# Dividing the probabilities of a cross-attention step on two engines: ScalarE takes the second head, GpSimd keeps the first

### What is the reference?

```python
q = (text_hidden @ Wq).reshape(B, T_text, N_HEADS, HEAD_DIM).transpose(0, 2, 1, 3)   # 16 heads of 128
k = (vision_tokens @ Wk).reshape(B, T_vis, N_KV_HEADS, HEAD_DIM).transpose(0, 2, 1, 3)  # 8 kv heads
v = (vision_tokens @ Wv).reshape(B, T_vis, N_KV_HEADS, HEAD_DIM).transpose(0, 2, 1, 3)
k = jnp.repeat(k, GROUPS, axis=1); v = jnp.repeat(v, GROUPS, axis=1)
scores = jnp.einsum('bhtd,bhsd->bhts', q, k) / scale
attn = jax.nn.softmax(jnp.where(mask, scores, -jnp.inf), axis=-1)
out = jnp.einsum('bhts,bhsd->bhtd', attn, v)
return out.transpose(0, 2, 1, 3).reshape(B, T_text, N_HEADS * HEAD_DIM) @ Wo
```

### What was edited?

The division of head 1 leaves the GpSimd queue. ScalarE does it instead, as a Copy with the inverse as its scale, behind the K fill of the same step and ahead of `out(i - 2)`. The semaphore `normed` becomes one per head, and TensorE's transposes wait for the one of their head.

```diff
-        total_ready, inv_ready, normed, probsT_ready = sem("total"), sem("inv_ready"), sem("normed"), sem("probsT")
+        total_ready, inv_ready, probsT_ready = sem("total"), sem("inv_ready"), sem("probsT")
+        normed = [sem(f"normed{h}") for h in range(2)]
...
-                    for h in range(2):
-                        n = 2 * i + h
-                        m = n % 4
-                        pool.wait_ge(inv_ready, n + 1)
-                        pool.tensor_scalar(probs[0:T, m, 0:SE], probs[0:T, m, 0:SE], inv[:, m:m + 1], None,
-                                           ALU.mult).then_inc(normed, 1)
+                    m = 2 * i % 4
+                    pool.wait_ge(inv_ready, 2 * i + 1)
+                    pool.tensor_scalar(probs[0:T, m, 0:SE], probs[0:T, m, 0:SE], inv[:, m:m + 1], None,
+                                       ALU.mult).then_inc(normed[0], 1)
...
+                def norm_second(i):
+                    m = (2 * i + 1) % 4
+                    act.wait_ge(inv_ready, 2 * i + 2)
+                    act.activation(probs[0:T, m, 0:SE], probs[0:T, m, 0:SE], ACT.Copy, scale=inv[:, m:m + 1]) \
+                        .then_inc(normed[1], 1)
...
                     exps(i)
                     for f in early_fills(i):
                         fill(f)
+                    norm_second(i)
                     if i >= 2:
                         out(i - 2)
...
-                        pe.wait_ge(normed, n + 1)
+                        pe.wait_ge(normed[h], i + 1)
```

### Where does the old version spend its time?

The page is one execution under the profiler, slowest core; times in us unless marked ns, Lnnn a source line. Parts: engine busy times, 40 slices in busy tenths (PEclk is TensorE's granted clock), DMA queues, the critical chain, the costliest instruction groups (busy, mean ns, idle before and its releaser), DMA issues. The chain is left out here.

```text
span 2616.6 us, 45419 instructions
## 1 busy us (share of the span) xinstructions
PE 2451.6 (94%) x14878; PEld 2231.8 (85%) x14878; DVE 1759.5 (67%) x4953; ACT 1262.5 (48%) x3220; POOL 1050.3 (40%) x1475
## 2 busy tenths in 40 slices
PE   5999999689999999999999989999999999999598
PEld 5888888578998989899898979999999999898476
DVE  6878887375756666565757576666757576666676
ACT  4555554364545445454545454554545454545311
POOL 3433443043434334343434343444435343434354
PEclk9999999799999999999999999999999999999799
DMA  7221223331211212122222121111111111110543
GB/s 243 73 68 57 69 67 100 110 108 53 76 64 54 68 62 77 50 72 64 72 88 62 60 69 49 58 57 38 56 56 59 48 46 56 50 35 29 185 153 122
DMA packets 98213, 195.09 MB, mean 75 GB/s; under 512 B 19696, under 2 KB 50128, under 8 KB 97728
## 3 DMA queue, kind: packets, MB, share of 16 engines
q1 hardware_dynamic: 92192, 163.68, 19.7%
q0 software_dynamic: 5600, 18.41, 2.1%
q10 hardware_dynamic: 224, 10.49, 1.2%
HBM read 127.21 MB, written 75.81 MB: 78 GB/s over the span
## 5 line engine op out<-in xcount | busy, mean ns | idle before, releaser
L1242 POOL TENSOR_SCALAR x_probs<-x_probs,x_inv 112x376 f32<-112x376 f32 x512 | 634.5, 1250 | 190.3 <-DVE x_inv L1450 190.3
L1302 ACT ACTIVATE x_probs<-x_probs,x_bias 112x376 f32<-112x376 f32 x512 | 308.4, 603 | 423.1 <-POOL x_bias L1236 423.0
L1236 POOL TENSOR_SCALAR x_bias<-x_top 112x1 f32<-112x1 f32 x512 | 124.0, 242 | 957.3 <-DVE x_top L1422 957.0
L1570 PE MATMUL x_ps_f<-x_xT,x_wq 128*128 128x448 f32 x1536 | 344.4, 374 | 12.3 <-DVE x_ctxT L1400 5.8
L1584 PE MATMUL x_ps_r<-x_wo,x_oT 128*128 128x512 f32 x1344 | 343.8, 392 | 1.4 <-DVE x_wo L1355 1.4
L1521 PEld LDWEIGHTS x_ps_o<-x_pT,x_v 128*128 128x128 f32 (+1 forms) x2304 | 294.9, 191 | 30.4 <-DVE x_pT L1429 12.7
L1570 PEld LDWEIGHTS x_ps_f<-x_xT,x_wq 128*128 128x128 f32 x1536 | 283.0, 190 | 44.0 <-DVE x_v L1400 8.8
L1521 PE MATMUL x_ps_s<-x_kT,x_qT 128*112 128x376 f32 x1536 | 312.0, 338 | 3.0 <-DVE x_top L1422 3.0
L1521 PE MATMUL x_ps_f<-x_ctxT,x_wk 128*128 128x376 f32 x1536 | 308.3, 337 | 2.5 <-DVE x_kT L1400 1.3
L1521 PE MATMUL x_ps_f<-x_wv,x_ctxT 128*128 128x512 f32 (+1 forms) x1152 | 304.6, 402 | 4.8 <-DVE x_kT L1400 4.8
L1521 PE MATMUL x_ps_o<-x_pT,x_v 128*128 128x224 f32 (+1 forms) x2304 | 298.9, 274 | 8.4 <-DVE x_pT L1429 8.4
(11 more groups left out here) (205 smaller groups left out, 3825.7 us busy)
## 6 DMA issues: line engine op xcount, KB each, us to landing
x_ctxs<-x_ctxT SPq DMA_DIRECT2D x32, 752.0 KB, 4.1
x_ctxT<-x_ctxs SPq DMA_DIRECT2D x32, 752.0 KB, 4.3
x_xT<-h2T SPq DMA_DIRECT2D x16, 896.0 KB
room<-in_ctx_dram SPq DMA_DIRECT2D x32, 256.0 KB
m_wn<-in_L_ffn_W_dram SPq DMA_DIRECT2D x32, 256.0 KB
x2r<-sums SPq DMA_DIRECT2D x28, 257.5 KB, 3.3
w_xa<-in_x_dram SPq DMA_DIRECT2D x32, 224.0 KB, 3.9
w_xr<-in_x_dram SPq DMA_DIRECT2D x32, 224.0 KB, 3.1
```

What stands on the lines that cost most here:

```text
L1236: pool.tensor_scalar(bias[:, m:m + 1], top[:, m:m + 1], -0.1 * NEG, -SCALE, ALU.max, ALU.mult) \
L1242: pool.tensor_scalar(probs[0:T, m, 0:SE], probs[0:T, m, 0:SE], inv[:, m:m + 1], None, ALU.mult).then_inc(normed, 1)
L1302: act.activation(probs[0:T, m, 0:SE], probs[0:T, m, 0:SE], ACT.Exp, bias=bias[:, m:m + 1], scale=SCALE, accum_out=total[:, m:m + 1]).then_ ...
L1570: last = pe.matmul(out[:, 0:T4], wq[:, a, c, n * D:(n + 1) * D], xT[:, b_, c, :], start=c == 0 and (a, b_) == PASSES[0], stop=c == KC - 1 ...
```

### How fast was the old version?

| what | value |
|---|---|
| time, median of 3 (lowest to highest) | 2617.39 us (2616.61 to 2623.79) |
| profiled execution: time, span | 2618.37 us, 2616.6 us |
| PE busy | 2451.6 us (94%) |
| DVE busy | 1759.5 us (67%) |
| ACT busy | 1262.5 us (48%) |
| POOL busy | 1050.3 us (40%) |
| cross-attention steps | about 520 to 2420 us of the span |

### Faster or slower?

Slower: a run takes 0.68% more time than it did.

The change makes the kernel slower: 2636.2 us median (2634.45 to 2638.48, 4 runs) against 2618.23 us (2616.61 to 2623.79, 4 runs), 18.0 us more, ratio 1.0068 with a 95% interval of 1.0056 to 1.0081. The forecast was 2621 us, range 2615 to 2633 us.

A forecast was written before the change was run, and what follows sets the result against it. TensorE was taken to set the pace in the cross-attention, with the divisions off its path. Between 11 and 24 short steps at 0.3 us gave 3 to 7 us, taken as 4: from 2617.4 to 2621 us, range 2615 to 2633.

The forecast's parts named there:

- The main cause: ScalarE's queue, between K eviction and output eviction: the Copy's new place can cost, some 130 to 140 us more ScalarE work.
- Taking work off GpSimd buys nothing: Cross-attention: 1.25 us less GpSimd work per step, about 320 us over 256 steps, buys nothing directly.
- About 0.3 us of the delay come through in each short step: Short steps: VectorE's half starts about 0.25 us behind ScalarE's end, so about 0.3 of the 0.55 us reach TensorE.
- The number of steps: Between 11 and 24 short steps at 0.3 us give 3 to 7 us; 4 us taken.
- In a long step the delay vanishes: Long steps: ScalarE waits for TensorE after the output eviction anyway, so the 0.55 us vanish.
- The Copy's length: ScalarE's Copy on the 112x376 tile: estimated 0.5 to 0.55 us, against 603 ns for the exp.
- The rival: Copy also delays evictions in 50 medium-length steps by 0.4 us: about 2637 us; slower by over 0.3% had chance 0.28.

### Why was the prediction wrong?

**The main cause, which the forecast named and priced too low.** The division of the second head (611 ns, 0.52 us until the next instruction starts, and 0.14 us of waiting for its inverse) was put into ScalarE's queue ahead of the evictions of the output and of the transposed probabilities, on which TensorE's next product depends. They came 0.66 us later. The kernel went from 2618.2 to 2636.2 us. With an in-place Copy of the same tile at the same place in ScalarE's queue and both divisions left on GpSimd, the kernel took 2635.9 us against 2618.7 us; with the division moved to the end of ScalarE's step it took 2617.3 us. That is the cause shown from both sides. With a Copy of only 8 columns in that place, which keeps the wait for the inverse, it took 2622.5 us against 2618.7 us. The Trainium skill, in "Perfetto Trace Analysis", section "Tensor Engine Instruction (MATMUL, LD_WEIGHTS)", says that ScalarE, VectorE and GpSimd are strict FIFO; the traces here agree: in one short step of the kernel after the product with V had ended at 2021.95 us, and ScalarE evicted it at 2024.27 us, behind the division, while VectorE stood 0.35 us for that eviction.

**"Taking work off GpSimd buys nothing": right.** The transposes had 0.0 us idle before them, before and after. With nobody dividing the second head the kernel took 2618.5 us against 2618.7 us.

**"About 0.3 us of the delay come through in each short step": the term that was mis-sized.** A short step is one without output-projection or query work; there are three in each of eight places. The 24 lost 11.8 us, 0.49 us each, and the 15 of them that ran at full clock in both traces 0.44 us each, not 0.3 us. Two things are in this. First, the forecast added 0.55 us to ScalarE's queue, "with little or no stall for the inverse", and it was 0.66 us. The stall can be read in the kernel before: the inverse of the second head starts there at 2010.65 us and takes 0.16 us, so it is ready at 2010.81 us, while ScalarE is free for its next instruction at 2010.70 us.

```profile
2008.22 0.54 DVE L1422 CUSTOM_DVE_ANT_0 x_probs<-x_ps_s,x_mrow 112x376 f32<-112x376 f32 x1
...
2010.65 0.16 DVE L1450 RECIPROCAL x_inv<-x_total 112x1 f32<-112x1 f32 x1
...
2012.87 0.54 DVE L1422 CUSTOM_DVE_ANT_0 x_probs<-x_ps_s,x_mrow 112x376 f32<-112x376 f32 x1
```

Less the slack of 0.25 us between ScalarE and VectorE, 0.66 us leave 0.41 us. Second, the forecast looked at one step, as if every step began afresh. But in a short step the engines run in a loop: VectorE's half of the transposed probabilities, then the mask of the next step, GpSimd's bias, ScalarE's exp, K eviction, output eviction, and the probabilities again. Before the change that loop already took longer than TensorE's own work: from the mask at 2008.22 us to the mask at 2012.87 us it is 4.65 us, while TensorE went from one step's scores to the next in 4.4 us. The change made it 5.08 us, 0.43 us more, and what one step is late the next one inherits: in the second half the three of a place lose about 0.65, 0.2 and 0.7 us, in the first half at full clock 0.0, 0.0 and 1.0 us. With the division ahead of the evictions in those 24 steps alone the kernel took 2631.1 us against 2619.2 us, with a part of that due to a lower granted clock; there the first of the three lost nothing in the last three places, so its 0.65 us come from the step ahead.

**The number of steps: too few were counted.** The forecast took 4 us out of a range of 3 to 7 us, that is 13 steps at 0.3 us, because the product had been seen waiting 11 times. A step that had not waited before was not safe: it had less slack than the 0.66 us, or passed its delay on to the next. All 24 belonged in the sum; at 0.44 us they give 10.6 us.

**"In a long step the delay vanishes": true of most, and failed in some ten of 232.** Seven long steps of the second half lost 0.42 to 0.54 us each, 3.3 us in all. There ScalarE does wait for TensorE before the next eviction, as the forecast said, but VectorE does not: behind its late half of the output stand the addition of the output tile, the row statistics (in the second half only), and then the V eviction, whose bank the query product needs. Here is that step in the kernel before, from the timeline:

```profile
2043.96 0.38 DVE L1438 TENSOR_TENSOR x_oT<-x_ps_o,x_oT 128x224 fp32r<-128x224 f32 x1
2044.26 0.68 DVE L1405 TENSOR_TENSOR sums<-x_ps_r,sums 128x512 f32<-128x512 f32 x1
...
2044.98 0.69 DVE L1365 BATCH_NORM_STATS2 x_st<-sums 128x6 f32<-128x512 f32 x1
...
2045.80 0.66 DVE L1400 TENSOR_TENSOR x_v<-x_ps_f,x_v 128x512 fp32r<-128x512 f32 x1
...
2046.52 2.71 PE L1570 MATMUL x_ps_f<-x_xT,x_wq 128*128 128x448 f32 x12 [0.27 <-DVE x_v L1400]
```

And in the kernel after:

```profile
2057.71 0.39 DVE L1444 TENSOR_TENSOR x_oT<-x_ps_o,x_oT 128x224 fp32r<-128x224 f32 x1 [0.35 <-ACT x_oT L1293]
2058.02 0.68 DVE L1411 TENSOR_TENSOR sums<-x_ps_r,sums 128x512 f32<-128x512 f32 x1
...
2058.74 0.69 DVE L1371 BATCH_NORM_STATS2 x_st<-sums 128x6 f32<-128x512 f32 x1
...
2059.57 1.37 DVE L1406 TENSOR_TENSOR x_v<-x_ps_f,x_v 128x512 fp32r<-128x512 f32 x2
...
2060.28 2.71 PE L1576 MATMUL x_ps_f<-x_xT,x_wq 128*128 128x448 f32 x12 [0.70 <-DVE x_v L1406]
```

VectorE has no idle time between these instructions but the new 0.35 us, and TensorE's wait goes from 0.27 to 0.70 us. With the division one place later, behind the output's eviction, these steps lost nothing, while the kernel still took 2631.6 us against 2619.2 us, for the short steps and others where the division now stood ahead of the context's evictions.

**The Copy's length.** The estimate was 0.5 to 0.55 us; it took 611 ns. A Copy with a fixed scale took 519 ns, so 92 ns are the price of a scale read from a tile. The Trainium skill, "ScalarE: Activation LUTs", section "What ACT_TABLE_LOAD costs", gives 186 ns + 0.833 ns per element with immediates and about 93 ns more for each pointer operand, 499 and 592 ns for 376 elements; the trace agrees within 20 ns. The estimate of the length was not what failed: the next instruction starts 0.52 us behind the Copy's start. The wait of 0.14 us ahead of it was the part left out.

**The rival.** The forecast's strongest way to the slow side gave 2637 us. Its direction was right, and that its time came out is luck: not 50 medium steps at 0.4 us, but 24 short ones at 0.49 us, 7 query steps with 3.3 us, and 2.9 us scattered over the rest. Of that rest 2.2 us lie in three steps near ScalarE's splits of new weights; which instruction passes the delay on there was not isolated.

**The granted clock: in neither the forecast nor the rival.** In the kernel after it fell to 0.50 for 3.4 us in steps 9, 71, 123 and 137, where the trace of the kernel before has 1.00; before had 6.8 us of it in steps 6 and 7. From the places that ran at full clock in both, about 2 of the 18 us are put down to it, an estimate. Ahead of the fall in step 71 TensorE had stood 2.00 us for VectorE's half of the K fill; in the kernel before it stood 2.02 us at the same point, and the clock stayed at 1.00. So the added delay does not explain that fall. Step 123 lost 0.5 to 0.6 us in every trace in which the clock fell there or in the step ahead, also with nobody dividing the second head, and 0.0 us with the division at the end of the step, where it did not fall. Whether the change makes such stretches more frequent is open.

### What carries over to other kernels?

An engine that is idle for half of the time is not free where the new work stands: ask what stands behind it in the queue, and who waits for that. The same 156 us of ScalarE work cost 18 us ahead of the evictions and nothing behind them, where the engine waits for its next input anyway. Ask also when the new work's own input is ready: an inverse that comes 0.11 us after the engine is free holds back all that stands behind it. And measure slack step by step, along every engine's queue in the path: a low total of waits only says that few steps are over the edge, not how far the others are from it, and where steps form a loop a delay is inherited and not absorbed. Before a lag is put down to the change, compare the granted clock of the two traces stretch by stretch.

### What did the runs show of the hardware?

A ScalarE Copy of 112x376 float32 took 611 ns with its scale from a tile and 519 ns with a fixed one; of 112x8 it took 209 ns. The next instruction in the queue started about 0.1 us before the recorded end of each (0.52, 0.43 and 0.12 us after its start), so a recorded duration overstates what an added instruction takes from a busy ScalarE. The same section of the Trainium skill's "ScalarE: Activation LUTs" puts this overlap at about 93 ns, and the traces agree. GpSimd took 1250 ns for the same tile. Whether it had one or two of them in a step changed no VectorE time that can be seen: the eviction of the transposed probabilities took 498 ns with two and 500 ns with one.
